# Moving a load between block transfers and a weight block's rounding to an earlier place

## The diff under test

SyncE loads the last batch's xT after eight of the sixteen block transfers of the attention, where it did so after all of them. VectorE prepares third 8 (`magic_numbers(8)`) before it adds the first rows of batch 2, ScalarE shifts third 8 before it squares the last column block, and GpSimd rounds third 8 with the layer norm factors of batch 3 between its second and third operation; the inverse root of the bound comes behind the rounding, where it stood behind the first operation. VectorE adds the last rows of batch 3 before the final rounding step of third 9, where it did so after it.

```diff
--- before.py
+++ after.py
@@ -242,10 +242,10 @@
                                      turned[32 * i:32 * (i + 1), 4 * g:4 * (g + 1), :, :].rearrange("p k t c -> p (k t c)")
                                      ).then_inc(hT_landed[b], 16)
 
-            def place_attn():
+            def place_attn(half):
 
                 sp.wait_ge(attn_turned, NT)
-                for i in range(4):
+                for i in range(2 * half, 2 * half + 2):
                     for g in range(4):
                         sp.dma_start(last_attnT[32 * g:32 * (g + 1), i, :, :].rearrange("p k n -> p (k n)"),
                                      turned_attn[32 * i:32 * (i + 1), 4 * g:4 * (g + 1), :, :].rearrange("p k t c -> p (k t c)")
@@ -293,8 +293,9 @@
             load_weights(10)
             load_weights(11)
             load_column(5)
-            place_attn()
+            place_attn(0)
             load_xT(3)
+            place_attn(1)
             load_weights(12)
             place_rows(0)
             for t in range(13, 3 * NJ):
@@ -375,14 +376,12 @@
                 m, w = magic[:, t % 3, :], raw[:, t % 6, :]
                 pool.wait_ge(magic_done, t + 1)
                 nc.gpsimd.tensor_scalar(m, m, FLOOR, None, ALU.max).then_inc(floored, 1)
-                if t == 8:
-
-                    pool.wait_ge(bound_done, 2)
-                    nc.gpsimd.tensor_tensor(bound_inv[:], bound[:], minus_half[:, 0:2], ALU.pow
-                                            ).then_inc(bound_done, 1)
                 pool.wait_ge(floored, t // 3 + 1)
                 pool.wait_ge(shifted, t + 1)
                 nc.gpsimd.tensor_tensor(w, m, w, ALU.add).then_inc(pool_summed, 1)
+                if t == 8:
+
+                    ln_factors(3, 0)
                 pool.wait_ge(pool_summed, t // 3 + 1)
                 pool.wait_ge(weights_done, t)
                 nc.gpsimd.tensor_tensor(down_q[:, t // 3, :, :].rearrange("p k c -> p (k c)"), m, w, ALU.subtract
@@ -394,8 +393,10 @@
             round_weights(5)
             ln_factors(0, 1)
             ln_factors(2, 0)
-            ln_factors(3, 0)
             round_weights(8)
+
+            pool.wait_ge(bound_done, 2)
+            nc.gpsimd.tensor_tensor(bound_inv[:], bound[:], minus_half[:, 0:2], ALU.pow).then_inc(bound_done, 1)
             ln_factors(1, 1)
             pool.wait_ge(weights_done, 3 * NJ)
             nc.gpsimd.memset(flaw, 0.0).then_inc(flaw_clear, 1)
@@ -622,13 +623,13 @@
             round_weights(6)
             x_parts(2)
             x_statistics(2)
+            magic_numbers(8)
             x1_rows(2, 0)
             turn_rows(0)
             x1_rows(2, 1)
             x_parts(last)
             x_statistics(last)
             x1_rows(2, 2)
-            magic_numbers(8)
             round_weights(7)
             x1_rows(2, 3)
             bound_products()
@@ -643,8 +644,8 @@
             x1_rows(last, 2)
             dve.wait_ge(down_s_landed, 16)
             nc.vector.tensor_scalar_mul(down_s[:], down_s[:], -0.5 / W_SHIFT).then_inc(down_s_done, 1)
+            x1_rows(last, 3)
             subtract_magic(9)
-            x1_rows(last, 3)
             magic_numbers(11)
 
             def fuse_up(b, j, q):
@@ -882,8 +883,8 @@
                 layernorm(0, l)
             shift_weights(7)
             square_column(4)
+            shift_weights(8)
             square_column(5)
-            shift_weights(8)
             shift_weights(9)
             for k in range(KT):
                 copy_hT_hi(0, k)
```

## What the kernel has to compute

```python
def _L0_xattn_ref(teacher_logits, teacher_features, Wq, bq, Wk, bk):
    query = jnp.einsum('bnc,dc->bnd', teacher_features, Wq) + bq
    key = jnp.einsum('bnc,dc->bnd', teacher_features, Wk) + bk
    energy = jnp.einsum('bnd,bmd->bnm', query, key)
    attention = jax.nn.softmax(energy, axis=-1)
    return jnp.einsum('bln,bmn->blm', teacher_logits, attention)

def _quantized_matmul(x, w, scale):
    wq = w.astype(jnp.float8_e4m3fn).astype(x.dtype)
    return jnp.einsum('bsi,io->bso', x, wq) * scale

def _L0_ffn_ref(x, gate_w, up_w, down_w, gate_scale, up_scale, down_scale):
    gate = jax.nn.silu(_quantized_matmul(x, gate_w, gate_scale))
    up = _quantized_matmul(x, up_w, up_scale)
    return _quantized_matmul(gate * up, down_w, down_scale)

# x: (4, 512, 512), context: (4, 512, 256), gate and up: (512, 1536), down: (1536, 512)
x = x + _L0_xattn_ref(_layernorm(x), ctx_1024, Wq, bq, Wk, bk)
x = x + _L0_ffn_ref(_layernorm(x), gate_w, up_w, down_w, gate_scale, up_scale, down_scale)
```

## Baseline

| | us |
|---|---|
| median of 3 runs | 349.8 (349.2 to 350.08) |
| the profiled execution's own time | 349.75 |
| its span in the profile | 348.0 |
| PE (TensorE matmul) busy | 340.3 (98%) |
| DVE (VectorE) busy | 221.6 (64%) |
| ACT (ScalarE) busy | 176.5 (51%) |
| POOL (GpSimd) busy | 132.7 (38%) |

### Its profile

How to read it: one execution, slowest core, us unless ns; L and a number is a source line. 1 busy time by engine, 2 the same in 40 slices (tenths; PEclk the granted TensorE clock), 3 DMA queues, 4 the chain that set the end, 5 groups by cost and what they waited for, 6 DMA issues and landing times.

```text
span 348.0 us, 4274 instructions
## 1 busy us (share of the span) xinstructions
PE 340.3 (98%) x1386; PEld 157.9 (45%) x1409; DVE 221.6 (64%) x346; ACT 176.5 (51%) x266; POOL 132.7 (38%) x94
## 2 busy tenths in 40 slices
PE   8999999999999999999999999999999999999995
PEld 6454544543444444444444444444444444444442
DVE  0699888989988788866546536744662453243246
ACT  2578769742656763733567454545823423422230
POOL 1066624019400100025059825624994029980001
PEclk9999999999999999999999999999999999999999
DMA  7999799357324001200000220000013001520003
GB/s 262 426 417 410 265 390 368 110 160 215 121 60 123 0 0 49 72 0 0 0 0 1 53 68 3 0 0 0 0 37 83 0 2 75 197 90 0 2 0 121
DMA packets 12493, 36.35 MB, mean 104 GB/s; under 512 B 2368, under 2 KB 2624, under 8 KB 10688
## 3 DMA queue, kind: packets, MB, share of 16 engines
q1 hardware_dynamic: 12192, 35.80, 29.6%
q10 hardware_dynamic: 288, 0.39, 0.3%
HBM read 26.75 MB, written 4.19 MB: 89 GB/s over the span
## 4 chain that ended last, share of the span: by engine, by line
PE 87%; DVE 10%; issue 2%; POOL 0%; DVEq 0%
PE bank L1063 23%; PE bank L1064 23%; PE bank L1073 12%; PE bank L1072 10%; PE bank L1012 8%; PE bank L963 4%; PE bank L976 4%; DVE x_all L501 1%; DVE part L427 1%; PE bank L1020 1%; PE bank L991 1%; DVE attnT L744 1%; DVE attnT L739 1%; DVE raw L466 1%; DVE ctxT L517 1%
## 5 line engine op out<-in xcount | busy, mean ns | idle before, releaser
L656 DVE SCALAR_TENSOR_TENSOR attn<-bank,scales,attn 128x512 f32<-128x512 f32 x48 | 36.0, 749 | 72.7 <-PE bank L1064 70.2
L1063 PE MATMUL bank<-hT,gate_q 128*128 128x512 f16 x192 | 72.8, 379 | 0.7 <-DVE x_all L501 0.7
L1064 PE MATMUL bank<-hT,gate_q 128*128 128x512 f16 x192 | 72.8, 379 | 0.0
L1063 PE MATMUL bank<-hT,up_q 128*128 128x512 f16 x192 | 72.8, 379 | 0.0
L1064 PE MATMUL bank<-hT,up_q 128*128 128x512 f16 x192 | 72.8, 379 | 0.0
L902 ACT ACTIVATE f_hi<-attn 128x512 f16<-128x512 f32 x46 | 29.0, 630 | 83.0 <-DVE attn L656 83.0
L1073 PE MATMUL bank<-down_q,f_lo 128*128 (+1 forms) x180 | 68.2, 379 | 1.0
L661 DVE TENSOR_TENSOR f_lo<-attn,f_hi 128x512 f16<-128x512 f32 x46 | 44.1, 960 | 29.9 <-ACT f_hi L902 29.9
L1072 PE MATMUL bank<-down_q,f_hi 128*128 (+1 forms) x165 | 62.5, 379 | 0.2
L899 ACT ACTIVATE attn<-bank,scales 128x512 f32<-128x512 f32 x48 | 32.6, 680 | 40.3 <-PE bank L1064 40.2
L342 POOL TENSOR_TENSOR magic<-magic,raw 128x1024 f32<-128x1024 f32 x18 | 44.5, 2473 | 15.0 <-ACT raw L767 13.5
(11 more groups left out here) (94 smaller groups left out, 410.7 us busy)
## 6 DMA issues: line engine op xcount, KB each, us to landing
raw<-in_w_all SPq DMA_DIRECT2D x18, 512.0 KB, 7.0
column<-in_w_cols SPq DMA_DIRECT2D x6, 1024.0 KB, 11.0
x_all<-in_x_rows SPq DMA_DIRECT2D x4, 1024.0 KB, 12.2
xT<-in_x_cols SPq DMA_DIRECT2D x4, 1024.0 KB, 8.3
ctxT<-ctxT SPq DMA_DIRECT2D x64, 64.0 KB, 2.0
out_x<-x_all SPq DMA_DIRECT2D x12, 256.0 KB, 2.0
ctxT<-in_ctx_cols SPq DMA_DIRECT2D x7, 256.0 KB, 6.9
hT<-hT SPq DMA_DIRECT2D x16, 64.0 KB, 2.0
```

The lines of the kernel that those rows point to most:

```text
L656: nc.vector.scalar_tensor_tensor(fused[:, q, :], gu_bank[q][1][:], col(scales, j * 2 + (IT + q)), silu[:, q, :], ALU.mult, ALU.mult).then_ ...
L1063: mm(dst[:], lhsT, hT_hi[b % 2][:, k, :], start=(k == 0), stop=False)
L1064: t = mm(dst[:], lhsT, hT_lo[b % 2][:, k, :], start=False, stop=(k == KT - 1))
```

## On the chip

New time over old: 0.9944, so faster.

The changed kernel took 348.12 us (median of six runs, 347.33 to 348.45) against 350.05 us of the kernel before (median of six runs): a ratio of 0.9944 with a 95% interval of 0.9928 to 0.9961, or 1.9 us faster.

The account below looks back on a forecast made before the run. TensorE, busy 98% of the span, was taken as the bound, so only its idling could be gained: 0.79 + 0.69 = 1.48 us plus about 0.1 us, 349.8 - 1.6 = 348.2 us, range 347.4 to 349.2 us.

Parts of the forecast that it names:

- VectorE's 2.31 us: Tiny VectorE operation at 86.03 us, read as held up by GpSimd's rounding step from 85.97 us, which took 2.35 us.
- Only TensorE's idle time can be gained: TensorE is busy 98% of the span; only its idling between batch 2's mixing and second feed-forward product can be gained.
- the wait for xT: Gap before batch 3's mixing at 80.29 us: 0.79 us of TensorE idling, claimed to close with the earlier load.
- the wait for the last row addition: Gap before the second feed-forward product at 98.44 us: 0.69 us of TensorE idling, claimed to close too.
- the term of 0.1 us: Added to both gaps because idling is counted from modelled ends of overlapping matmuls: about 0.1 us.
- The two gaps as terms of one sum: Idling ahead of batch 3's mixing and of the second product, added: 0.79 + 0.69 = 1.48 us.
- VectorE must keep up: Stages after batch 3's mixing run 0.8 us earlier; VectorE should follow, since moving GpSimd's rounding removes most hold-ups.
- The load's time: xT's load after eight transfers: issue near 69.1 us, 5.7 us to landing, there by 75 us, before about 79.5 us.
- the way to a slower kernel: Transfers queue behind xT, GpSimd holds up transposes: batch 3's mixing 1.7 us later, 350.8 us; slower given 0.06.
- Third 8's preparation in a pause: VectorE's preparation of third 8 goes into a pause, helping the second gap close; no cost was counted.
- The last row addition ahead of 1.2 us of rounding: Before the second product: the row addition no longer stands behind third 9's last rounding step, helping close the 0.69 us gap.

## Review

### Why the prediction was right, and where its steps were not

The forecast was 348.2 us, 1.6 us faster; measured were 348.12 us against 350.05 us, 1.9 us faster (ratio 0.9944, interval 0.9928 to 0.9961).

**The main cause.** GpSimd's rounding of third 8 no longer runs beside the two small operations of VectorE that make the scales, so VectorE comes 3.4 us earlier (counted from the start of batch 2's mixing, up to which nothing was changed) to the layer norm and the row additions that TensorE waits for. Before, an operation on 128x1 values took 2.31 us and one on 128x12 values 2.09 us, each ending with a GpSimd operation that had started just ahead; for the second one these are the lines of the kernel before:

```profile
...
88.40 2.36 POOL L388 TENSOR_TENSOR down_q<-magic,raw 128x1024 bf16<-128x1024 f32 x1
...
88.69 2.09 DVE L550 TENSOR_SCALAR scales<-scales,f_scale 128x12 f32<-128x12 f32 x1
...
```

In the changed kernel they took 0.16 and 0.22 us. The gain lies at these two: VectorE starts the first of them 0.6 us later than before (21.08 against 20.50 us on that clock) and its next large operation behind them 3.44 us earlier (21.73 against 25.17 us). With two useless GpSimd additions put at that place in the changed kernel they took 2.31 and 2.08 us again, and the kernel took 349.48 us beside 349.63 us of the kernel before (ratio 1.0001): the whole gain was gone. With the load and the row addition moved and the rounding left in its old place the last matmul came 0.72 us earlier than before on that clock and not 1.92 us, so with the other two parts in place the moved rounding is worth 1.20 us of the 1.92 us.

The prediction read VectorE's 2.31 us as time in which GpSimd held it up, and this step held. The Trainium skill, page "SBUF — State Buffer", section "Who interferes with whom", says that an instruction of VectorE with two inputs in SBUF contends with a GpSimd instruction that reads SBUF, and that the one that comes later is blocked altogether, not slowed. The trace agrees for the first of the two, which reads two columns of one tile: 2.31 us beside GpSimd, 0.16 us alone. It does not agree everywhere: before the change a VectorE operation on 128x24 values with two inputs in SBUF took 0.35 us in the middle of a GpSimd operation with one input (81.12 to 84.87 us), so it was not blocked until that operation ended, and the same operation took 1.95 us beside a GpSimd operation with two inputs in the changed kernel; why stays open. The same section says that one with at most one SBUF input outside certain modes does not contend; here four transposes took 2.48 us both with GpSimd idle (before) and beside its first rounding step (after), and four block statistics 2.46 us both with GpSimd idle and beside its second rounding step. The second small operation has one tile and one factor for each partition as inputs: that it was held is shown, by which rule is not.

**Only TensorE's idle time can be gained.** This held: the prediction named two gaps, the wait for xT and the wait for the last row addition, and both are gone; in the 245 us behind them TensorE gained 0.01 us.

**The size of the gaps.** The prediction added the idle times of the profile, 0.79 + 0.69 us, and an estimate of 0.1 us, since the profile counts idling from modelled ends of matmuls that overlap. Counted from start to start the gaps were 0.95 and 0.86 us, 0.33 us more than the idle times, and 0.10 us came within batch 3's mixing, which took 14.00 us behind its wait and 13.90 us without one: 1.92 us with the 0.01 us behind. So the term of 0.1 us for what the idle times leave out was too small by 0.3 us.

**The two gaps as terms of one sum.** They are not independent. With the load moved alone, mixing started 0.95 us earlier and the kernel took 349.45 us (ratio 0.9997, 0.9986 to 1.0007): nothing gained, for VectorE's chain waited for no TensorE work and came no earlier. TensorE waited the 0.95 us away further on: 0.11 us ahead of the first product, 0.43 us within it, for parts of the layer norm, and 0.42 us more in the second gap. With the rounding and the row addition moved and the load left in its old place the kernel took 348.20 us (ratio 0.9964, 0.9951 to 0.9977), 1.08 us faster by the trace. So the load is worth 0.84 us by the traces, but only once VectorE is ahead; the times alone do not show these 0.84 us, since the interval overlaps that of the changed kernel. The prediction said that VectorE must keep up, and gave the reason why it would.

**The load's time.** Forecast were an issue near 69.1 us and 5.7 us to landing; it was issued at 69.21 us and landed after 6.3 us, and the block transfers that shared the time with it took 3.1 us in the median (before: 2.0 us). Mixing of batch 3 started at 79.04 us without a wait, so the way to a slower kernel that the prediction named, block transfers that queue behind xT and transposes held up by GpSimd, cost nothing (the transposes took 2.48 us as before).

**Third 8's preparation in a pause.** The prediction counted it as free. It took 0.69 us of a wait of VectorE for GpSimd's layer norm factors, but the GpSimd operation that ran beside it took 1.38 us (before: 1.01 us), and VectorE's next row addition started 0.38 us later than before (6.52 against 6.14 us after the start of batch 2's mixing). TensorE did not wait for it.

**The last row addition ahead of 1.2 us of rounding.** The prediction counted on this for the second gap. It was not needed: with the old order put back in the changed kernel the time was 348.03 us (ratio 0.9956), and the last matmul stood at the same distance to 0.01 us. The row addition then starts 0.92 us later, and still ends 1.59 us before TensorE needs the bank that it frees. The step was worth something only where VectorE was still late: with load and row addition moved but the rounding left in place the kernel took 349.18 us (ratio 0.9982), and of the 1.13 us by which the second product came earlier, 0.41 us went back, for VectorE came to the first gating (its product of gate and up results) no earlier than before, 33.37 against 33.36 us after the start of batch 2's mixing, and TensorE waited 0.5 us for it.

### What to carry to other kernels

When a tiny operation shows a time many times its usual one, look for what another engine started just ahead of it and ended with it; here two of them cost 4 us of a chain, and moving GpSimd's work in time was worth more (1.20 us) than the order on VectorE itself (0.74 us with the rounding in its old place, nothing with it moved). When two gaps lie on one engine, ask for each what its releaser waits for: if the second releaser runs on its own, the time gained at the first gap is waited away further on. And measure a gap from start to start of the pipelined engine, since the idle time in the profile leaves out the overlap (0.79 us shown, 0.95 us gained).

### What the hardware showed that was not expected

The hold-up did not vanish, it moved: in the changed kernel the first operation on the bound, 128x24 values from two inputs, took 1.95 us beside GpSimd's last rounding step (82.29 to 84.24 us, the step ended at 84.20 us), where it had taken 0.35 us. It cost nothing: TensorE waited for no result of VectorE behind it. The 0.35 us are not from an idle GpSimd, as the kernel before shows:

```profile
...
81.12 3.75 POOL L377 TENSOR_SCALAR magic<-magic 128x1024 f32<-128x1024 f32 x1
...
82.81 0.35 DVE L523 TENSOR_TENSOR scales_sq<-consts 128x24 f32<-128x24 f32 x1
...
```

So it matters which operation GpSimd runs: this one has one input, the rounding step that held VectorE up has two. Both kernels with the rounding in its old place and the load moved show the 0.35 us again. Earlier in the profile before, a rounding step of VectorE with two inputs took 1.94 us beside such a one-input operation (usual: 1.22 us) and ended ahead of it (42.58 against 43.23 us), so that was a hold-up for part of it only. Spans on GpSimd are rough, and no rule is shown. The row addition that ran beside the start of the same step (81.63 us), with one input in PSUM, took its usual 0.74 us.

In seven profiles of kernels that are the same up to there, batch 2's mixing started between 64.80 and 66.11 us. This spread, set in the first 11 us, is as large as some of the differences in question, so spans of single profiles would have misled: 348.4 us for the kernel with the added GpSimd work against 348.0 us before, where the distances show 0.15 us in its favour.
